# Row norms that go to every partition through memory, in place of matmuls that spread them

## The chip, the cores and the metric

The program runs on the 8 cores of one Trainium2 chip. Each core has a TensorE (PE), a VectorE (DVE), a ScalarE (ACT), a GpSimd (POOL) and a SyncE (SP) that issues the loads; they work side by side and wait for each other through semaphores. All 16 transfer (DMA) engines of a core serve all its queues. The metric is the device time of one launch, in microseconds, of the slowest core; lower is better.

## The reference

One layer in float32 over x of 4096 rows of 512: causal linear attention with rms-normed input, then a feed-forward part with ternary weights, each added to its input and layer-normed.

```
xn = x * rsqrt(mean(x*x, -1) + eps)
q, k, v = silu(xn Wq^T), silu(xn Wk^T), silu(xn Wv^T);  g = sigmoid(xn Wg^T)
kv = 0                                   # 512 x 512, carried from block to block
for each block of rows:  o = tril(q k^T) v + q kv;   kv += k^T v
x = layernorm(x + (o * g) Wp^T)
x = layernorm(x + (silu(x U^T) * (x G^T)) D^T)     # U, G, D: round(W / mean|W|) clipped to -1..1, times mean|W|
```

The row norm, rsqrt(mean(x*x) + eps), is a number per row of x. Where the rows of x lie along the free dimension (x transposed, 128 features on the partitions), that number has to be there on every partition, one value per column.

## The kernel before

Each core owns 512 rows (four tiles of 128) and computes the state kv of all rows before them itself, from up to 28 chunks of 128 rows (zeros where there are fewer). Nothing is exchanged between cores. Float32 products are made of three float32r passes of a high and a low part (`passes`, L493 to 497), so a 128x512x128 product is 3 matmuls.

Chunks 0 to 3 are projected directly (`early`), chunks 4 and 5 by `project`; chunks 6 to 27 go in eleven pairs q = 1 to 11 (`pair(q)`, L573 to 606). A pair's keys and values, a 2 by 2 block product, are computed with seven block products of Winograd's kind, which PE issues in the order P1, P2, P6, P7, P5, P3, P4. Between them stand the products of the pair before that add to the state (`add_to_state`, 12 matmuls a chunk). So a pair is 42 + 24 = 66 matmuls. The sums of x blocks that this needs mix rows of two chunks, so x has to be multiplied with its row norms first.

What stands around a pair's norms, for pair q + 1 while PE works on pair q:

- ACT squares and sums the rows of x (`square_x`, L880) for pair q + 2; POOL makes the norms of the pair's two chunks from that, 128 x 2 numbers (`rms_of`, L1365 and L1367, in `norms_of`). POOL also makes `norm`, the norm held above a floor, and `rest` = rms / norm (L1375, L1377, L1379).
- PE spreads `norm` (`spread_norms`, L546 to 559): two 128x128 matmuls of a broadcast column against an identity, into the PSUM bank of the Y product, behind P2 of pair q.
- DVE multiplies the transposed x with them (`scale_x`, L1088), forms the four sums of blocks (`combine_x`, L1102 to 1107), and makes low parts (`low_x` L1112, `low_combined` L1117). ACT makes the high parts (`split_x` L898, `split_combined` L903), and keeps copies of a bank between the products that share it (`keep`, L873), on which P5, P3 and later products wait. The silu of the four results uses `rest` as its scale (`silu_of`, L855).
- DVE and ACT run their lists strictly in order: `scale_x(q + 1)` stands behind the first sum of pair q (`add_up(q, K_A)`, L1132) on DVE, and `split_x(q + 1)` ahead of `keep(q, "P6")` on ACT.

POOL's list (L1350 to 1423): in the first 50 us it also combines the key and value weights into t_raw (L1386 to L1393) and casts them into `w_t` (L1396, four casts), which DVE splits (`low_t`, L1123). Behind `norms_of(4)` and behind `norms_of(9)` stands one cross-partition sum each (`partition_all_reduce`, L1406) with a load of library code ahead of it and one behind it. Their results are the thresholds of the ternary weights (`thresholds`, on DVE in the passes q = 3 and q = 8). After the pairs POOL makes the norms of the own rows (`rms_own`, L1410). PE spreads them, four 128x128 float32 products (L681), DVE copies them to `rms_row` (L1227), and `scale_bank` (L1061) multiplies the projections k, q and g of the own rows with `rms_row`. `rms_row` lies on the buffer `magnitudes`, which ACT's last sum of |W| (L910, counted by `abs_done`) must have left.

## Time and profile before

| | |
|---|---|
| median of 3 runs | 397.02 us (396.99 to 398.73) |
| the profiled execution | 397.12 us, span of its slowest core (core 1) 395.4 us |
| spans of the eight cores | 394.4 to 395.4 us |
| granted clock of TensorE, mean | 0.997 to 1.000 of full speed (the 2.4 GHz level) |
| PE busy | 388.9 us, 98% of the span |
| PEld, DVE, ACT, POOL busy | 75%, 65%, 56%, 19% |
| transfers | 41.24 MB, 104 GB/s over the span; up to 320 GB/s in the first 40 us |

The span is counted from the first to the last instruction of a core; the launch takes 1.7 us more than it. All times below are microseconds from the start of the span of core 1. The views to read are: the waits of PE (is it ever idle), the chain that ended last (what the end follows from), and the timelines of POOL, DVE, ACT and PE in the same stretch, for the room between the moment when a norm is ready and the one when it is needed.

### The profile page before, as it was taken

What the parts mean: (1) busy time and instruction counts of PE and PEld (TensorE: products, weight loads), DVE (VectorE), ACT (ScalarE), POOL (GpSimd) and SP (SyncE); (2) the same over time, 40 slices, a digit from 0 to 9 for tenths busy, and PEclk for the clock granted to TensorE, in tenths of its full rate; (3) what the DMA queues carried; (4) which work ended last, traced back from release to release, by engine and by line L of the source; (5) the groups of instructions that cost most, each with busy time, mean ns of one, the idle gap of its engine ahead of it and who ended that gap; (6) DMA issues with size and microseconds to landing.
All of it is one profiled execution on the core that took longest, in us unless ns stands there. A gap on an engine that the chain in (4) does not pass through costs nothing.

```text
span 395.4 us, 5183 instructions; the slowest of 8 cores (394.4 to 395.4 us)
## 1 busy us (share of the span) xinstructions
PE 388.9 (98%) x1902; PEld 298.0 (75%) x1902; DVE 258.6 (65%) x377; ACT 222.3 (56%) x387; POOL 74.4 (19%) x97
## 2 busy tenths in 40 slices
PE   8999999999999999999999999999999999999995
PEld 7888878888888888888888888889887844444443
DVE  2557994769888886889875669895526432224463
ACT  4579588787777688667569536445212432223300
POOL 1078921303404403134001000000003100000011
PEclk9999999999999999999999999999999999999998
DMA  8999632802665535053080732540000000000011
GB/s 201 276 265 320 216 87 83 254 4 57 220 187 174 161 113 154 2 168 97 2 264 15 232 129 65 154 154 2 0 2 0 2 0 2 1 2 0 0 55 53
DMA packets 12410, 41.24 MB, mean 104 GB/s; under 512 B 1376, under 2 KB 1632, under 8 KB 12256
## 3 DMA queue, kind: packets, MB, share of 16 engines
q1 hardware_dynamic: 12384, 40.90, 34.0%
q8 instruction: 15, 0.25, 0.2%
q14 instruction: 11, 0.09, 0.1%
HBM read 39.85 MB, written 1.05 MB: 103 GB/s over the span
## 4 chain that ended last, share of the span: by engine, by line
PE 91%; DVE 3%; issue 3%; ACT 2%; POOLq 0%; POOL 0%; DVEq 0%; ACTq 0%
PE work L496 43%; PE state L496 21%; PE state L741 14%; PE work L748 5%; PE work L516 3%; PE state L516 3%; PE state L650 1%; DVE kv_parts L1073 1%; ACT t L830 1%; DVE w_t L1123 1%; PE work L714 1%; PE work L557 0%; ACT rows L880 0%; DVE x_raw L1088 0%; PE work L681 0%
## 5 line engine op out<-in xcount | busy, mean ns | idle before, releaser
L496 PE MATMUL state<-kv_parts 128*128 128x512 f32 x336 | 83.2, 391 | 0.0
L496 PEld LDWEIGHTS state<-kv_parts 128*128 128x128 f32 x336 | 62.3, 188 | 12.6
L1073 DVE TENSOR_TENSOR kv_parts<-t,kv_parts 128x512 fp32r<-128x512 f32 x56 | 46.0, 827 | 21.2 <-ACT kv_parts L862 17.5
L741 PE MATMUL state<-yT,codes 128*128 128x512 f16 (+1 forms) x352 | 57.4, 321 | 0.0
L741 PEld LDWEIGHTS state<-yT,codes 128*128 128x128 fp8e4 x352 | 29.2, 98 | 26.3
L855 ACT ACTIVATE t<-t,rest 128x512 f32<-128x512 f32 x33 | 23.8, 720 | 22.4 <-DVE t L1132 22.4
L496 PE MATMUL work<-w_t,x_odd 128*128 128x512 f32 x144 | 35.6, 389 | 0.0
L496 PE MATMUL work<-w_kv,x_even 128*128 128x512 f32 x138 | 33.5, 390 | 0.0
L496 PEld LDWEIGHTS work<-w_t,x_odd 128*128 128x128 f32 x144 | 27.0, 188 | 5.6
L1315 DVE SCALAR_TENSOR_TENSOR h<-silu_u,ffn_scale,state 128x512 f32<-128x512 f32 x16 | 12.0, 747 | 29.5 <-PE state L741 27.5
L496 PEld LDWEIGHTS work<-w_kv,x_even 128*128 128x128 f32 x138 | 25.8, 188 | 5.3
L496 PE MATMUL work<-w_t,x_even 128*128 128x512 f32 x120 | 29.6, 389 | 0.0
L862 ACT ACTIVATE kv_parts<-t 128x512 fp32r<-128x512 f32 x44 | 27.7, 630 | 1.1
L748 PE MATMUL work<-codes,hT 128*128 128x512 fp8e4 (+1 forms) x128 | 27.4, 366 | 0.0
L496 PE MATMUL work<-w_kv,x_odd 128*128 128x512 f32 x108 | 26.6, 390 | 0.4 <-DVE x_odd L1112 0.4
L496 PEld LDWEIGHTS work<-w_t,x_even 128*128 128x128 f32 x120 | 22.5, 188 | 4.7
L1365 POOL TENSOR_SCALAR ssq<-ssq 128x2 f32<-128x2 f32 (+1 forms) x13 | 6.4, 494 | 101.6 <-ACT rows L880 87.1
L1029 ACT ACTIVATE hT<-h 128x512 f16<-128x512 f32 x16 | 10.1, 629 | 27.4 <-DVE h L1315 27.4
L496 PEld LDWEIGHTS work<-w_kv,x_odd 128*128 128x128 f32 x108 | 20.2, 188 | 5.0 <-DVE x_odd L1112 0.9
L1132 DVE TENSOR_TENSOR t<-work,of_p_p 128x512 f32<-128x512 f32 x22 | 15.1, 687 | 12.3 <-ACT of_p_p L873 12.3
L748 PEld LDWEIGHTS work<-codes,hT 128*128 128x128 f16 x128 | 12.5, 98 | 13.5
L873 ACT ACTIVATE of_p_p<-work 128x512 f32<-128x512 f32 x22 | 12.9, 588 | 13.5 <-PE work L496 13.5
(165 smaller groups left out, 655.4 us busy)
## 6 DMA issues: line engine op xcount, KB each, us to landing
rows<-x_rows SPq DMA_DIRECT2D x14, 512.0 KB, 8.1
x_raw<-x_pairs SPq DMA_DIRECT2D x12, 512.0 KB, 7.8
stage_r<-w_ffn SPq DMA_DIRECT2D x10, 512.0 KB, 8.4
stage_e<-w_ffn SPq DMA_DIRECT2D x8, 512.0 KB, 6.9
stage_s<-w_ffn SPq DMA_DIRECT2D x8, 512.0 KB, 5.9
late<-w_late SPq DMA_DIRECT2D x6, 512.0 KB, 5.8
stage_c<-w_ffn SPq DMA_DIRECT2D x6, 512.0 KB, 4.6
raw_vk<-w_vk SPq DMA_DIRECT2D x8, 256.0 KB, 7.2
```

Of the source, the lines that this page charges most:

```text
L496: mm = pe.matmul(dst, lhs(a), rhs(b), start=start and n == 0, stop=stop and n == 2, skip_group_check=True)
L516: mm = pe.matmul(bank((kind, t))[:], x_early[:, a, k, t * P:(t + 1) * P], w_kv[:, n, b, k, :], start=k == 0 and (a, b) == PARTS[0], stop=k ...
L741: mm = pe.matmul(dst[:, cols], codes[:, which * ET + t, k * P:(k + 1) * P], yT[:, part, k, cols], start=part == 0 and k == 0, stop=part == ...
L748: mm = pe.matmul(dst, hT[:, part, t, tt * P:(tt + 1) * P], codes[:, 2 * ET + t, cols], start=t == 0 and part == 0, stop=t == ET - 1 and pa ...
L855: act.activation(slot32(use), src, ACT.Silu, scale=rest[:, use[1]:use[1] + 1]).then_inc(quarter_silu, 1)
L862: act.activation(parts_of(use, 0), slot32(use), ACT.Copy).then_inc(hi_ready, 1)
L873: act.activation(dst[:], bank_y(q)[:], ACT.Copy).then_inc(snapshot_taken, 1)
L1029: act.activation(hT[:, 0, t, :], h32[:], ACT.Copy).then_inc(hhi_ready, 1)
L1073: dve.tensor_tensor(parts_of(use, 1), slot32(use)[:, 0:cols], parts_of(use, 0).bitcast(F32), ALU.subtract).then_inc(lo_ready, 1)
L1132: dve.tensor_tensor(slot32(use), src[:], kept[:], ALU.add).then_inc(quarter_added, 1)
L1315: dve.scalar_tensor_tensor(out=h32[:], in0=silu_u[:, t % 2, :], scalar=ffn_scale[:, 1:2], in1=state[2 + t % 2][:], op0=ALU.mult, op1=ALU.m ...
L1365: pool.tensor_scalar(ssq[:, cols], ssq[:, cols], 1.0 / D, RMS_EPS, ALU.mult, ALU.add).then_inc(rms_eps_ready, 1)
```

## The change

The norms no longer go through PE. For each pair, POOL's queue stores the 128 x 2 norms to a small tensor in memory, waits for that store to land (`norms_stored`), and loads them back on all 128 partitions, 256 numbers each, into one of two slots of `norm_rows`. `scale_x` waits for that load and reads `norm_rows` (SBUF) where it read the PSUM bank. `norm`, `rest`, the floor and the identity in float32r go, with their three POOL instructions a pair, and the silu has no scale. The own rows' norms go the same way, 512 numbers into `rms_row`, once `abs_done` allows it; PE's four products and DVE's copy go. The ring of banks for the own rows begins with k now. The waits for the Y bank, formerly in `spread_norms`, stand ahead of P1.

```diff
-        def spread_norms(q):
-            pe.wait_ge(norm_ready, q)
-            pe.wait_ge(ident_ready, 1)
...
-            for n, c in enumerate(chunks_of(q)):
-                mm = pe.matmul(norm_bank(q)[:, n * P:(n + 1) * P], norm[:, c:c + 1].broadcast_to((P, P)), ident_r[:], start=n == 0,
-                               stop=True, skip_group_check=True)
-            mm.then_inc(norms_spread, 1)
...
             pe.wait_ge(x_scaled, q)
+            if q <= 2:
+                pe.wait_ge(bank_read, ORDER_ROWS["pv", FIRST + q - 1])
+            else:
+                pe.wait_ge(quarter_silu, quarter(q - 2, V_A))
             multiply(q, bank_y(q), A11, k_rows(0))
...
-            if q + 1 < PAIRS:
-                spread_norms(q + 1)
...
-        for t in range(TT):
-            mm = pe.matmul(bank(("n", 0))[:, t * P:(t + 1) * P], rms_own[:, t:t + 1].broadcast_to((P, P)), ident[:], start=t == 0,
-                           stop=True, skip_group_check=True)
-        mm.then_inc(row_spread, 1)
...
-            act.activation(slot32(use), src, ACT.Silu, scale=rest[:, use[1]:use[1] + 1]).then_inc(quarter_silu, 1)
+            act.activation(slot32(use), src, ACT.Silu).then_inc(quarter_silu, 1)
...
-            dve.wait_ge(norms_spread, q)
+            dve.wait_ge(norms_spread[q % X_SLOTS], 16 * ((q + 1) // X_SLOTS))
             raw = x_raw[:, q % X_SLOTS]
-            norms = norm_bank(q)[:, 0:2 * P].rearrange("p (c t) -> p c t", c=2).unsqueeze(2).broadcast_to((P, 2, KT, P))
+            norms = norm_rows[:, q % X_SLOTS].rearrange("p (c t) -> p c t", c=2).unsqueeze(2).broadcast_to((P, 2, KT, P))
             dve.tensor_tensor(raw, raw, norms, ALU.mult).then_inc(x_scaled, 1)
...
-        dve.wait_ge(row_spread, 1)
-        dve.tensor_copy(rms_row[:], bank(("n", 0))[:]).then_inc(rms_row_ready, 1)
-        dve.wait_ge(rms_row_ready, 1)
+        dve.wait_ge(rms_row_ready, 16)
...
-            pool.tensor_scalar(norm[:, cols], rms[:, cols], NORM_FLOOR, None, ALU.max).then_inc(norm_ready, 1)
-            pool.wait_ge(norm_ready, q)
-            pool.tensor_tensor(rest[:, cols], norm[:, cols].bitcast(F32), minus_one[:], ALU.pow).then_inc(inverse_ready, 1)
-            pool.wait_ge(inverse_ready, q)
-            pool.tensor_tensor(rest[:, cols], rest[:, cols], rms[:, cols], ALU.mult).then_inc(rest_ready, 1)
+            pool.dma_start(norms[q].rearrange("c p -> p c"), rms[:, cols], allow_slow_non_contiguous=True).then_inc(norms_stored, 16)
+
+        def spread_norms(q):
+            pool.wait_ge(norms_stored, 16 * q)
+            if q > X_SLOTS:
+                pool.wait_ge(x_scaled, q - X_SLOTS)
+            src = norms[q].rearrange("c p -> (c p)").unsqueeze(0).broadcast_to((P, 2 * P))
+            pool.dma_start(norm_rows[:, q % X_SLOTS], src).then_inc(norms_spread[q % X_SLOTS], 16)
...
             pool.tensor_tensor(t4, bottom[0], t2, ALU.subtract).then_inc(traw_ready, 1)
+            spread_norms(1)
             pool.wait_ge(traw_ready, 4)
...
             norms_of(q)
+            spread_norms(q)
             for m in SUMMED_IN:
...
+        pool.wait_ge(rms_own_ready, 1)
+        pool.dma_start(norms_own.rearrange("c p -> p c"), rms_own[:], allow_slow_non_contiguous=True).then_inc(rms_own_stored, 16)
+        pool.wait_ge(rms_own_stored, 16)
+        pool.wait_ge(abs_done, PIECES)
+        pool.dma_start(rms_row[:], norms_own.rearrange("c p -> (c p)").unsqueeze(0).broadcast_to((P, OWN))).then_inc(rms_row_ready, 16)
```

How it moves instructions. First POOL's list where the weights are combined and cast (line numbers of the new kernel are lower: its L1336 and L1338 are the L1365 and L1367 of before, L1368 and L1372 are L1393 and L1396). Before:

```order
L1365 TENSOR_SCALAR ssq<-ssq 128x2 [waits ssq_ready]
L1367 TENSOR_TENSOR rms<-ssq,minus_half 128x2 [waits rms_eps_ready]
L1375 TENSOR_SCALAR norm<-rms 128x2 [waits rms_ready]
L1377 TENSOR_TENSOR rest<-norm,minus_one 128x2 [waits norm_ready]
L1379 TENSOR_TENSOR rest<-rest,rms 128x2 [waits inverse_ready]
L1393 TENSOR_TENSOR t_raw<-raw_vk,t_raw 128x1024 [waits traw_ready]
L1396 CAST w_t<-t_raw 128x1024 [waits traw_ready]
```

And in the changed kernel:

```order
L1336 TENSOR_SCALAR ssq<-ssq 128x2 [waits ssq_ready]
L1338 TENSOR_TENSOR rms<-ssq,minus_half 128x2 [waits rms_eps_ready]
L1346 DMA norms<-rms 128x2x1 [waits rms_ready]
L1368 TENSOR_TENSOR t_raw<-raw_vk,t_raw 128x1024 [waits traw_ready]
L1354 DMA norm_rows<-norms 128x256 [waits norms_stored]
L1372 CAST w_t<-t_raw 128x1024 [waits traw_ready]
```

The casts of w_t now stand behind a transfer issue that waits for the store of the norms.

POOL's list around a cross-partition sum, from the norms of one pair to those of the next (the ISA rows without a tile are the loads of library code). Before:

```order
L1379 TENSOR_TENSOR rest<-rest,rms 128x2 [waits inverse_ready]
L1406 ISA
L1406 ISA msum_all<-msum 128x1 [waits msum_ready]
L1365 ISA
L1365 TENSOR_SCALAR ssq<-ssq 128x2 [waits ssq_ready]
```

And in the changed kernel:

```order
L1346 DMA norms<-rms 128x2x1 [waits rms_ready]
L1354 DMA norm_rows<-norms 128x256 [waits x_scaled,norms_stored]
L1382 ISA
L1382 ISA msum_all<-msum 128x1 [waits msum_ready]
L1336 ISA
L1336 TENSOR_SCALAR ssq<-ssq 128x2 [waits ssq_ready]
```

The code load of L1406, the sum and the code load behind it now stand behind the wait for the store of the pair before.

PE's list where the pairs end and the own rows begin. Before:

```order
L496 MATMUL work<-w_t,x_odd 128x512 x5
L681 MATMUL work<-ident,rms_own 128x128 [waits quarter_silu,rms_own_ready]
L681 MATMUL work<-ident,rms_own 128x128 x3
L496 MATMUL work<-x_own,w_kv 128x512 [waits quarter_added,latelo_ready]
```

And in the changed kernel:

```order
L491 MATMUL work<-x_own,w_kv 128x512 [waits quarter_silu,latelo_ready]
L491 MATMUL work<-x_own,w_kv 128x512 x11
```

The first product of the own rows follows P4 of the last pair directly, and still waits for the low parts of x_own (`latelo_ready`).

## Rows read from the trace of the kernel before

**Rows 1.** Waits of PE: waiting line, releaser, us in total, times, longest

```profile
PE work L496 <- DVE x_odd L1112: 0.4, 1, 0.4
```

**Rows 2.** Chain that ended last: start us, us, what

```profile
175.12 0.17 PE work L557 x2
175.29 2.80 PE state L496 x12
...
205.55 2.72 PE state L496 x12
...
217.79 0.89 PE work L681 x8
```

**Rows 3.** Timeline of POOL, early: start us, us, line, operation, count, idle before

```profile
35.11 0.70 POOL L1367 TENSOR_TENSOR rms<-ssq,minus_half 128x2 f32<-128x2 f32 x1
...
40.21 6.78 POOL L1396 CAST w_t<-t_raw 128x1024 fp32r<-128x1024 f32 x4
```

**Rows 4.** Timeline of POOL, the last cast alone

```profile
44.96 2.03 POOL L1396 CAST w_t<-t_raw 128x1024 fp32r<-128x1024 f32 x1
```

**Rows 5.** Timeline of DVE, early

```profile
42.05 4.03 DVE L1123 TENSOR_TENSOR w_t<-t_raw,w_t 128x1024 fp32r<-128x1024 f32 x2
46.01 1.21 DVE L1088 TENSOR_TENSOR x_raw<-x_raw,work 128x1024 f32<-128x1024 f32 x1
...
50.27 1.22 DVE L1123 TENSOR_TENSOR w_t<-t_raw,w_t 128x1024 fp32r<-128x1024 f32 x1
```

**Rows 6.** Timeline of POOL around the first cross-partition sum

```profile
74.09 1.47 POOL L1367 TENSOR_TENSOR rms<-ssq,minus_half 128x2 f32<-128x2 f32 x1
...
90.45 0.18 POOL L1365 TENSOR_SCALAR ssq<-ssq 128x2 f32<-128x2 f32 x1 [7.48 <-issue]
90.71 1.26 POOL L1367 TENSOR_TENSOR rms<-ssq,minus_half 128x2 f32<-128x2 f32 x1
```

**Rows 7.** Timeline of POOL around the second cross-partition sum

```profile
150.16 1.47 POOL L1367 TENSOR_TENSOR rms<-ssq,minus_half 128x2 f32<-128x2 f32 x1
...
159.06 0.40 POOL L1406 PARTITION_ALL_REDUCE msum_all<-msum  x1 [6.08 <-issue]
166.48 0.30 POOL L1365 TENSOR_SCALAR ssq<-ssq 128x2 f32<-128x2 f32 x1 [7.01 <-issue]
166.86 1.79 POOL L1367 TENSOR_TENSOR rms<-ssq,minus_half 128x2 f32<-128x2 f32 x1
```

**Rows 8.** Timeline of DVE: scale_x of pairs 5 and 10

```profile
100.69 1.21 DVE L1088 TENSOR_TENSOR x_raw<-x_raw,work 128x1024 f32<-128x1024 f32 x1
...
176.39 1.21 DVE L1088 TENSOR_TENSOR x_raw<-x_raw,work 128x1024 f32<-128x1024 f32 x1
```

**Rows 9.** Timeline of ACT in pair 4: split_x(5) and the copy behind P6

```profile
103.39 0.83 ACT L898 ACTIVATE x_odd<-x_raw 128x768 fp32r<-128x768 f32 x1
104.12 0.57 ACT L873 ACTIVATE of_p<-work 128x512 f32<-128x512 f32 x1
```

**Rows 10.** Timeline of PE in pair 4: P5

```profile
105.27 1.52 PE L496 MATMUL work<-w_t,x_even 128*128 128x512 f32 x6
```

**Rows 11.** Transfers: what, queue, count, KB each, us from issue to landing; end

```profile
out<-y SPq DMA_DIRECT2D x1, 64.0 KB, 1.8
```

**Rows 12.** The same, 148 to 160 us

```profile
x_raw<-x_pairs SPq DMA_DIRECT2D x1, 512.0 KB, 4.7
```

**Rows 13.** The same, 30 to 46 us

```profile
rows<-x_rows SPq DMA_DIRECT2D x1, 512.0 KB, 9.7
```

**Rows 14.** Timeline of SP: one issue of a load

```profile
66.41 0.33 SPq L424 DMA_DIRECT2D stage_s<-w_ffn  x1
```

**Rows 15.** Timeline of DVE where the own rows begin

```profile
216.97 1.23 DVE L1052 TENSOR_TENSOR x_own<-late,x_own 128x1024 fp32r<-128x1024 f32 x1 [1.44 <-ACT x_own L806]
...
221.59 0.68 DVE L1227 COPY rms_row<-work 128x512 f32<-128x512 f32 x1
```

**Rows 16.** Timeline of POOL where the own rows begin

```profile
212.41 1.01 POOL L1410 TENSOR_TENSOR rms_own<-ssq_own,minus_half 128x4 f32<-128x4 f32 x1
```

More of the change, by code:

```diff
@@ L51 @@
 LN_EPS = 1e-5
-NORM_FLOOR = 1e-30
 QUANT_EPS = 1e-8
@@ L85 @@
 ORDER_COLUMNS = {use: n + 1 for n, use in enumerate(BY_COLUMNS)}
-OWN_RING = [("n", 0)] + OWNED
+OWN_RING = OWNED
 ORDER_OWN = {use: n for n, use in enumerate(OWN_RING)}
@@ L207, in build @@
     minus_half = sb("minus_half", [P, FIRST], F32)
-    minus_one = sb("minus_one", [P, 2], F32)
-    norm = sb("norm", [P, PREFIX], F32R)
-    rest = sb("rest", [P, PREFIX], F32)
-    ident_r = sb("ident_r", [P, P], F32R)
+    norm_rows = sb("norm_rows", [P, X_SLOTS, 2 * P], F32)
     ssq = sb("ssq", [P, PREFIX], F32)
@@ L280, in build @@
     LAST_BANKS = (work[TT - 1], state[0])
+    norms = nc.dram_tensor("norms", (PAIRS, 2, P), F32, kind="Internal").ap()
+    norms_own = nc.dram_tensor("norms_own", (TT, P), F32, kind="Internal").ap()
     def x_parts(q):
@@ L312, in bank_y @@
         return work[1] if q % 2 else work[3]
-    def norm_bank(q):
-        return bank_y(q)
     def slot32(use):
@@ L346, in build @@
     traw_ready, thi_ready, tlo_ready = sem("traw_ready"), sem("thi_ready"), sem("tlo_ready")
-    norm_ready, rest_ready, norms_spread, inverse_ready, ident_ready = (sem(n) for n in ("norm_ready", "rest_ready", "norms_spread", "inverse_ready", "ident_ready"))
+    norms_stored = sem("norms_stored")
+    norms_spread = [sem(f"norms_spread{s}") for s in range(X_SLOTS)]
     x_scaled, combined = sem("x_scaled"), sem("combined")
@@ L354, in build @@
     whi_ready, wlo_ready, latehi_ready, latelo_ready = (sem(n) for n in ("whi_ready", "wlo_ready", "latehi_ready", "latelo_ready"))
-    ssq_own_ready, ms_own_ready, rms_own_ready, row_spread, rms_row_ready = (
-        sem(n) for n in ("ssq_own_ready", "ms_own_ready", "rms_own_ready", "row_spread", "rms_row_ready"))
+    ssq_own_ready, ms_own_ready, rms_own_ready, rms_own_stored, rms_row_ready = (
+        sem(n) for n in ("ssq_own_ready", "ms_own_ready", "rms_own_ready", "rms_own_stored", "rms_row_ready"))
     bank_full, bank_read, bank_scaled, function_done = (sem(n) for n in ("bank_full", "bank_read", "bank_scaled", "function_done"))
@@ L376, in wait_bank_read @@
     def wait_bank_read(engine, use):
-        if use[0] == "n":
-            engine.wait_ge(rms_row_ready, 1)
-        elif scaled(use):
+        if scaled(use):
             engine.wait_ge(bank_scaled, ORDER_COLUMNS[use])
@@ L670, in _ @@
         add_to_state(1)
-        spread_norms(1)
         project("pv", V_, b)
@@ L676, in _ @@
             pair(q)
-        pe.wait_ge(rms_own_ready, 1)
-        free_bank(("n", 0))
-        for t in range(TT):
-            mm = pe.matmul(bank(("n", 0))[:, t * P:(t + 1) * P], rms_own[:, t:t + 1].broadcast_to((P, P)), ident[:], start=t == 0,
-                           stop=True, skip_group_check=True)
-        mm.then_inc(row_spread, 1)
         pe.wait_ge(latelo_ready, WQ)
@@ L846, in silu_of @@
             use = quarters(q)[which]
-            act.wait_ge(rest_ready, q)
             if which == V_A:
@@ L1172, in _ @@
         dve.memset(minus_half[:], -0.5).then_inc(consts_ready, 1)
-        dve.memset(minus_one[:], -1.0).then_inc(consts_ready, 1)
         for k in range(KT):
@@ L1359, in _ @@
                            channel_multiplier=-1).then_inc(consts_ready, 1)
-        pool.wait_ge(consts_ready, 4)
+        pool.wait_ge(consts_ready, 3)
         def rms_of(first, last, done):
@@ L1396, in combine_weights @@
                 pool.tensor_copy(w_t[:, 0, n], t_raw[:, n]).then_inc(thi_ready, 1)
-        pool.tensor_copy(ident_r[:], ident[:]).then_inc(ident_ready, 1)
         rms_of(0, FIRST, 1)
```

6 lines of the change are left out of this document (removed).

## Prediction

> **What bounds the kernel now.** I read the waits of PE first. PE waits for another engine's data once, 0.4 us, at the first product of pair 1, for DVE's low part of x [rows 1]; apart from its start it is never idle. Then the chain that ended last [rows 2]: it is PE's own list nearly everywhere, so the removed matmuls are time on the path, and the question is whether anything that replaces them arrives too late for PE. For that I read the timelines of POOL, DVE and ACT side by side: when norms are ready, when scale_x starts, and what behind it PE needs first.
>
> **What is removed.** A spread for one pair is 0.17 us in the chain, and the 12 state matmuls behind it take 2.80 us [rows 2], where the same 12 without a spread ahead, in the last pair, take 2.72 us (205.55, same group). So a spread costs 0.25 us. There are eleven. The one for pair 1 lies ahead of the only place where PE waits for DVE, and is worth nothing there. The ten others lie in a list that never waits: 10 x 0.25 = 2.50 us. The four float32 products of the own rows take 0.89 us, from 217.79 [rows 2]. Behind them the first k product needs the low part of x_own, which DVE ends at 216.97 + 1.23 = 218.20 [rows 15], 0.41 us after PE comes to that place; the trace lets neighbouring instructions overlap by up to 0.1 us. I take a wait of 0.35 us, so 0.55 of the 0.89 us is gained (bounds 0.48 and 0.89). Sum of gains: 3.05 us. The silu without a scale and scale_x with a second SBUF operand I cost at nothing by themselves: low_t, the same size with both inputs in SBUF, takes 1.22 us undisturbed against 1.21 us for scale_x [rows 5].
>
> **What is added: two transfers in a row.** No transfer of POOL's queue is in this trace. I need two prices. From issue to landing: at least 1.8 us, a 64 KB store on idle transfer engines [rows 11]; at most, outside of the first 50 us, the 4.7 us of a 512 KB load beside one other [rows 12]. I take 3.4 us, about the middle, since the store is 256 pieces of 4 bytes and the load 128 of 1 KB. In the first 50 us, with the queues full, a 512 KB load lands after 9.7 us [rows 13]; for small ones I take 4.2 us. POOL's own time for an issue: SP takes 0.33 us [rows 14], and the slowest operation of POOL on two columns 1.79 us [rows 7]; I take 1.2 us. Call X the time from the finished norms to the load being issued, which is how long POOL's list is held, and L the time to the landed rows. X = 3.4 + 1.2 = 4.6 us, L = 2 x 3.4 = 6.8 us; bounds 2.1 and 3.6, or 6.5 and 9.4 us; neither can be below nothing, as both are time that POOL or DVE waits.
>
> **An ordinary pair hides it.** Norms of pair 9 are ready at 150.16 + 1.47 = 151.63 [rows 7], and scale_x(9) runs one pair ahead of scale_x(10), at about 176.39 - 15.21 = 161.2 [rows 8], since a pair is 66 matmuls of 2.72/12 us and the 0.25. That is 9.5 us of room, and L is 6.8. Cost nothing; without that cover it would cost the excess at every one of some seven pairs.
>
> **How late scale_x may be.** In pair 4, scale_x(5) ends at 101.90, and ACT comes to split_x(5) at 103.39 [rows 8, 9]: 1.49 us of room. The copy behind P6 stands behind it on ACT and ends at 104.69; P5 needs it and starts at 105.27 [rows 9, 10]: 0.58 us. Together 2.07, less the 0.25 us by which PE now comes earlier to P5: 1.8 us. Beyond that PE stops.
>
> **The two pairs behind a cross-partition sum.** There POOL's list holds a code load, the sum and a second code load between one pair's norms and the next, and X is now ahead of them. Pair 5: norms of pair 4 ready at 75.56 [rows 6], + X + 6.08 (code load) + 0.40 (sum) [rows 7] + 7.48 (code load) + 1.52 (from 90.45 to the norms at 91.97) [rows 6] + L = 91.04 + 11.4 = 102.44. Needed at 100.69 [rows 8], 0.50 earlier since PE gains 0.25 in each of two pairs: 100.19. Late by 2.25, over the room by 0.45 us. Pair 10: 151.63 + 4.6 + 6.08 + 0.40 + 7.01 + 2.17 (166.48 to 168.65) + 6.8 = 178.69 [rows 7], needed at 175.89 [rows 8]; late by 2.8, over by 1.0 us. Whoever waits there: DVE stands at scale_x with add_up, the low parts and the coding of weights behind it, ACT at split_x with the copy behind P6 behind it, PE at P5. DVE catches up in the idle stretches of the pair.
>
> **The first pair.** POOL's list has the four casts behind the issue of the load. The norms of pair 1 are ready at 35.81 and the casts begin at 40.21 [rows 3]; the three dropped instructions leave that room. With 4.2 us for the store and 1.2 for the issue they begin at 41.2, 1.0 us later. DVE's low_t follows cast by cast: its two take 4.03 us for 2 x 1.22 us of work, since they alternate with the casts, and scale_x ran at 46.01 in 1.21 us while the last cast, 44.96 to 46.99, was still going [rows 4, 5]. That scale_x read PSUM; the new one has two SBUF inputs like low_t. I take that it waits for the last cast to end, up to 1.0 us, and that 0.6 us comes back because one subtraction that stands between two casts today now falls in POOL's wait. Sum: 1.4 us, all of it on the path, as PE already waits for this chain.
>
> The Trainium skill's page "SBUF — State Buffer" (section "SBUF: two separate sides") says why: a DVE operation with two SBUF inputs and a GpSimd operation that reads SBUF exclude each other for a whole instruction. By that rule the new scale_x is held until the last cast ends; if only the rows of the PSUM operand held, the first pair would cost 0.4 instead of 1.4 us. The trace agrees where low_t took 2.0 us beside a cast and 1.22 without one.
>
> **Own rows.** rms_own is ready at 213.42 [rows 16]; with 6.8 us and some 0.6 for 256 KB, rms_row lands at about 220.8. DVE asks for it at 221.59 [rows 15], about when it lands, and the copy of 0.68 us goes. Even 5 us later it would cost little: the bank of the first k product is wanted again only after three more products and two state chunks, 13.6 us (5 x 2.72).
>
> **The sum.** Against the profiled execution, 397.12 us (0.1 over the median of 397.02): - 2.50 - 0.55 + 1.4 + 0.45 + 1.0 = 396.92. The forecast is 396.9 us: about no change, a gain on PE that is given back at three places.
>
> **Rivals.**
> 1. *All is hidden.* If a transfer takes 3.0 us or less from issue to landing, X + L is at most 3 x 3.0 + 1.2 = 10.2, and neither sum's pair stops PE (10.95 and 10.4 are the points). The first pair then costs 0 to 0.8 us. 397.12 - 3.05 + 0.5 = 394.6; with no cost at all 394.1. For it: the 1.8 us of a store on idle engines [rows 11]. Against it: bulk loads run in most of these stretches.
> 2. *The chain through POOL is too long.* At 4.7 us a transfer, X = 5.9, L = 9.4, X + L = 15.3: pair 5 stops PE by 4.35 us, pair 10 by 4.9, the first pair costs 2 to 2.5: 397.12 - 3.05 + 4.35 + 4.9 + 2.2 = 405.5. It is one mechanism, POOL's list held by its own store, and it decides from 3.8 us a transfer (X + L = 12.6: 1.65 + 2.2 + 1.4 against 3.05, 399.3). For it: 4-byte pieces written by a queue that runs on POOL, 4.7 us for loads in the same stretch [rows 12], eight cores of which the slowest counts. Against it: neither transfer is large.
> 3. *The matmuls cost less than they show*, because other waits take their place. PE's list has no other wait [rows 1]; then 397 plus whatever the first pair costs. It is inside the forecast's range and gets no chance of its own.
>
> The first rival is also what a page gives: the Trainium skill, "DMA: Bandwidth & Descriptors" (section "Anatomy of one DMA — SWDGE (gpsimd) path"), has about 2.0 us fixed for a DMA of GpSimd's queue plus its bytes at 436 GB/s, an estimate of 2.0 us for the store and 2.3 for the load, so X + L would be under the points named in rival 1. No run here shows such a transfer yet.
>
> **How the numbers follow.** Forecast (3.1 to 3.8 us a transfer, 395.0 to 399.3 with the first pair between 0.4 and 2): 0.38. All hidden: 0.30. Too long: 0.32. What a measurement of this kernel can tell from no change is about 0.5%, 2 us: 395.0 and 399.0. Most of the hidden case (0.26 of 0.30) is under 395.0; of the forecast's case 0.03 falls over 399.0. Faster 0.27, same 0.39, slower 0.34. The range reaches to the end of the hidden case, 394.0, and to the far bound of the long one, 405.0; outside stay transfers over 4.7 us with a first pair held by full queues, and gains over the sum. The forecast's own range is 395.0 to 399.3.
>
> **What the profile after would show.** Waits of PE: a wait for x_odd or x_scaled at pair 1 of 1 to 2 us (the first pair's step), and waits for the copies L873 in pairs 4 and 9 only (the sums' step). Timeline of POOL: issue at 35.9, second issue some 3.4 us or more later, casts from 41. The issue rows: the landing of both kinds. Pairs without a stop 14.96 us apart. Wrong would be: stops in every pair (L over 11), casts held for much longer than 1 us, or transfers that land in 2 us.

## The result and the profile after

The changed kernel takes **558.71 us** (median of 4 runs, 555.48 to 560.98), the kernel before 397.2 us beside it: 1.405 times the time, 95% interval 1.398 to 1.412. The forecast was 396.9 us with a range of 394.0 to 405.0. It missed by 162 us, and on the slow side. In some executions of any of these kernels the cores of one die, or of both, run at a lower granted clock and take some per cent longer; where a time below is one of those, its clock or the range of the runs stands beside it.

The head of the page and the chain that ended last, of the slowest core:

```profile
span 556.9 us, 5076 instructions; the slowest of 8 cores (552.3 to 556.9 us)
PE 408.4 (73%) x1872; PEld 308.1 (55%) x1872; DVE 257.7 (46%) x375; ACT 219.9 (39%) x387; POOL 57.3 (10%) x87
PEclk9999585979875969797987569998699999999999
...
PE 40%; DMA 39%; issue 11%; ACT 5%; POOL 3%; DVE 2%; POOLq 0%; SPq 0%; DVEq 0%; ACTq 0%
```

Before, the chain was PE's own list [rows 2]; now PE is 40% of it and transfers are 39%. The same chain, one piece after the other (start, us, what), for the norms of pairs 2 and 4:

```profile
62.42 18.74 DMA norms<-rms
...
81.45 10.13 DMA norm_rows<-norms
91.67 1.24 DVE x_raw L1062
...
107.72 1.33 ACT rows L854 x4
...
110.42 18.06 DMA norms<-rms
```

Read it as a ring. The store of pair 2's norms takes 18.7 us, their load 10.1, scale_x follows. Behind scale_x stand ACT's split_x and its copy behind P6, then some 10 us of PE's products and the sums on DVE; the squares of the rows for pair 4 (107.72) come last in ACT's list. POOL makes pair 4's norms of them, and the store of these begins. Two pairs take 110.42 - 62.42 = 48.0 us, where they took about 2 x 15.2.

The waits (waiting line, releaser: us in total, times, longest), where before there was one of 0.4 us [rows 1]:

```profile
POOL norm_rows L1354 <- DMA norms<-rms: 212.5, 11, 24.5
DVE x_raw L1062 <- DMA norm_rows<-norms: 134.3, 10, 33.2
PE work L491 <- ACT of_p L847: 113.0, 9, 31.3
ACT x_even L872 <- DVE x_raw L1062: 74.6, 5, 31.9
ACT x_odd L872 <- DVE x_raw L1062: 67.2, 5, 21.5
DVE w_q L1026 <- DMA rms_row<-norms_own: 22.3, 1, 22.3
PE work L491 <- DVE x_odd L1086: 17.6, 1, 17.6
POOL rms_row L1391 <- DMA norms_own<-rms_own: 17.0, 1, 17.0
PE work L491 <- DVE t L1035: 10.8, 1, 10.8
```

PE's stops are 17.6 us at pair 1, 113.0 in nine pairs at the copy behind P6, and 10.8 at the own rows: 141.4 us. PE is busy for 408.4 us instead of 388.9 although 30 matmuls fewer are in its list, so the matmuls that stayed became slower, by the 19.5 us and by what the removed ones took. Together 160.9; less the 0.4 of before, 160.5 of the 161.5 us between the spans of 556.9 and 395.4.

The timeline of POOL where pair 1's norms go out, which answers to [rows 3], and where the own rows' go out [rows 16]:

```profile
35.70 1.02 POOL L1346 DMA_DIRECT2D norms<-rms  x1 [0.31 <-POOL rms L1338]
...
54.75 0.59 POOL L1354 DMA_DIRECT2D norm_rows<-norms  x1 [15.58 <-DMA norms<-rms]
55.34 3.99 POOL L1372 CAST w_t<-t_raw 128x1024 fp32r<-128x1024 f32 x4
...
360.91 0.83 POOL L1388 DMA_DIRECT2D norms_own<-rms_own  x1 [0.29 <-POOL rms_own L1386]
378.71 0.56 POOL L1391 DMA_DIRECT2D rms_row<-norms_own  x1 [16.97 <-DMA norms_own<-rms_own]
```

An issue costs POOL 0.6 to 1.0 us. On this core the store lands some 18 us later, for 1 KB as for 2 KB. The casts begin at 55.3 instead of 40.2.

What else moves while a store is under way is in the table by stretch (us, busy time of PE, PEld, DVE, ACT and POOL with their instructions, PE's granted clock, share of the transfer engines, GB/s). The store of pair 2 was issued at 62.42 and released POOL at 81.45:

```profile
63.90:80.00 16.10, 10.91 (x39) 8.54 (x39) 7.92 (x12) 9.31 (x17) 0.00 (x0) 0.78 0.74 9
```

The transfer engines are busy for 74% of the stretch and move 9 GB/s.

### The profile page after: what moved, and what is told of

Same layout as the page of the kernel before. It is cut to its first block, busy times and chain, and to the rows that moved or that the text cites. A ratio compares the mean times of both kernels' runs of the same rounds, so it can differ in the third digit from the quotient of the medians.

```text
span 556.9 us, 5076 instructions; the slowest of 8 cores (552.3 to 556.9 us)
## 1 busy us (share of the span) xinstructions
PE 408.4 (73%) x1872; PEld 308.1 (55%) x1872; DVE 257.7 (46%) x375; ACT 219.9 (39%) x387; POOL 57.3 (10%) x87
## 4 chain that ended last, share of the span: by engine, by line
PE 40%; DMA 39%; issue 11%; ACT 5%; POOL 3%; DVE 2%; POOLq 0%; SPq 0%; DVEq 0%; ACTq 0%
DMA norms<-rms 25%; PE work L491 16%; PE state L716 10%; DMA norm_rows<-norms 8%; PE state L491 6%; PE work L723 4%; DMA norms_own<-rms_own 3%; DMA rms_row<-norms_own 2%; PE work L511 2%; PE state L511 1%; ACT rows L854 1%; POOL rms L1338 1%; DVE x_raw L1062 1%; ACT t L805 1%; POOL w_t L1372 1%
## 5 line engine op out<-in xcount | busy, mean ns | idle before, releaser
L491 PE MATMUL work<-w_t,x_odd 128*128 128x512 f32 x144 | 42.1, 441 | 69.9 <-ACT of_p L847 69.9
L491 PE MATMUL state<-kv_parts 128*128 128x512 f32 x336 | 87.4, 406 | 0.0
L491 PEld LDWEIGHTS state<-kv_parts 128*128 128x128 f32 x336 | 68.0, 202 | 15.5
L1062 DVE TENSOR_TENSOR x_raw<-x_raw,norm_rows 128x1024 f32<-128x1024 f32 x11 | 13.5, 1224 | 134.3 <-DMA norm_rows<-norms 134.3
L491 PE MATMUL work<-w_t,x_even 128*128 128x512 f32 x120 | 35.3, 442 | 43.2 <-ACT of_p L847 43.2
L1047 DVE TENSOR_TENSOR kv_parts<-t,kv_parts 128x512 fp32r<-128x512 f32 x56 | 45.5, 820 | 17.7 <-ACT kv_parts L836 14.8
L491 PE MATMUL work<-w_kv,x_odd 128*128 128x512 f32 x108 | 28.3, 410 | 17.6 <-DVE x_odd L1086 17.6
L872 ACT ACTIVATE x_even<-x_raw 128x768 fp32r<-128x768 f32 x5 | 4.2, 843 | 74.6 <-DVE x_raw L1062 74.6
L872 ACT ACTIVATE x_odd<-x_raw 128x768 fp32r<-128x768 f32 x6 | 5.0, 840 | 67.2 <-DVE x_raw L1062 67.2
L829 ACT ACTIVATE t<-t 128x512 f32<-128x512 f32 x33 | 20.7, 629 | 26.2 <-DVE t L1106 24.8
L1354 POOL DMA_DIRECT2D norm_rows<-norms x11 | 6.3, 575 | 212.5 <-DMA norms<-rms 212.5
L491 PE MATMUL work<-w_kv,x_own 128*128 128x512 f32 x48 | 13.8, 456 | 10.8 <-DVE t L1035 10.8
## 6 DMA issues: line engine op xcount, KB each, us to landing
stage_r<-w_ffn SPq DMA_DIRECT2D x10, 512.0 KB, 10.8
```

The lines of the kernel that those rows point to most:

```text
L491: mm = pe.matmul(dst, lhs(a), rhs(b), start=start and n == 0, stop=stop and n == 2, skip_group_check=True)
L829: act.activation(slot32(use), src, ACT.Silu).then_inc(quarter_silu, 1)
L872: act.activation(x_parts(q)[:, 0, 0:3, :], x_raw[:, q % X_SLOTS].rearrange("p c k t -> p (c k t)")[:, 0:3 * HALF], ACT.Copy).then_inc(xhi_ ...
L1047: dve.tensor_tensor(parts_of(use, 1), slot32(use)[:, 0:cols], parts_of(use, 0).bitcast(F32), ALU.subtract).then_inc(lo_ready, 1)
L1062: dve.tensor_tensor(raw, raw, norms, ALU.mult).then_inc(x_scaled, 1)
L1354: pool.dma_start(norm_rows[:, q % X_SLOTS], src).then_inc(norms_spread[q % X_SLOTS], 16)
```

## Experiments

The experiments ran on other chips than the runs above; there some cores, mostly four of the eight, are granted a clock of 0.92 in the kernel before too (416.8 us instead of 394.5), so before takes 418.5 to 418.9 us. So whole times are compared with before on the same chip, and landings and stops, unless said otherwise, are read on core 3, whose clock in before is 1.0 and whose span is 394 to 397 us, mostly 394 to 395. In all of them, as above, the eight cores store at about the same time; what one core's store costs alone was not tried.

### 1. The own rows alone

The kernel before with the own rows' part of the change.

```
+        pool.dma_start(norms_own.rearrange("c p -> p c"), rms_own[:], ...).then_inc(rms_own_stored, 16)
+        pool.wait_ge(rms_own_stored, 16)
+        pool.dma_start(rms_row[:], norms_own... .broadcast_to((P, OWN))).then_inc(rms_row_ready, 16)
```

> The kernel before, with the own rows' norms alone sent through memory (512 numbers, one store, one load, behind the pairs). My theory now: a store of 4-byte pieces from POOL's queue takes some 17 us to land wherever it stands, so this one part costs about what the changed kernel's trace shows at the own rows, 10.8 us of PE standing still, plus some matmuls at a lower clock, less the 0.9 us of the four products: 405 to 410 us. Rival, that the slowness belongs to the pairs alone (the first 330 us with bulk loads under way, the two slots): then the own rows' transfers land in 2 to 5 us and the time is 396 to 397 us.

Measured: 455.8 us against 418.5, with a clock down to 0.85 on two to four of the cores in each run, so the whole time says little. Cores 2 and 3, at 0.98 to 0.99, took 405.0 to 407.8 us in all three runs, as expected, and the one new stop of core 3 is at the k banks. Transfers (what, queue, count, KB each, median us to landing) and PE's wait:

```profile
rms_row<-norms_own POOLq DMA_DIRECT2D x1, 256.0 KB, 9.9
norms_own<-rms_own POOLq DMA_DIRECT2D x1, 2.0 KB, 18.0
...
PE work L496 <- DVE t L1055: 9.1, 1, 9.1
```

So the own rows by themselves stop PE by 9 us, near the 10.8 of the changed kernel. The prediction had this part at no cost.

### 2. Is it the load that reads one row for everyone?

Two kernels: the pairs' load takes 128 different rows, with the store kept; and no store of the pairs' norms at all, with the load of one row for all partitions kept. In both the pairs are scaled by other numbers.

```
-            src = norms[q].rearrange("c p -> (c p)").unsqueeze(0).broadcast_to((P, 2 * P))
+            src = x_own_rows[:, q % TT, 0:2 * P]
```

> The changed kernel, but the load of a pair's 256 numbers reads 128 different rows of 1 KB of an input, not one row 128 times; the store and the wait for it stay (the output is not the layer's). Theory A, the store's landing is the large part and the load is slow because every partition reads the same kilobyte: the store still takes 17 to 20 us, the load falls from 9.2 us (median) to 2 to 4 us, and the time falls from 559 to 480 to 510 us. Rival, the load is slow because it is a transfer of POOL's queue beside bulk loads: it stays near 9 us and the time within 2% of 559 us.

```
-            pool.dma_start(norms[q].rearrange("c p -> p c"), rms[:, cols], ...).then_inc(norms_stored, 16)
-            pool.wait_ge(norms_stored, 16 * q)
-            src = norms[q].rearrange("c p -> (c p)").unsqueeze(0).broadcast_to((P, 2 * P))
+            src = x_own_rows[0, q % TT, 0:2 * P].unsqueeze(0).broadcast_to((P, 2 * P))
```

> The changed kernel without the store of a pair's norms and without the wait for it; the load still reads one row of 1 KB 128 times, from an input (the output is not the layer's); the own rows as in the changed kernel. Theory A, the store of 4-byte pieces holds POOL and holds up all reads of memory while it lands: the pairs lose all their stops, bulk loads go back to 4 to 8 us, and what stays over 395 us is the own rows' stop, so 405 to 412 us. Rival, the load on one row is the real trouble (its packets took 1.3 us, not 0.16): stops in each pair stay, time over 450 us.

Measured: 539.4 us with other rows (one run, at a clock of 0.80 to 0.93), more than the 480 to 510 expected. The store still lands after 16.2 us, PE stops for 67.2 us in nine pairs, and the load takes 7.3 us (11.8 on this core in the changed kernel), not 2 to 4. Without the store 451.8 us (431.5 to 465.7; in the profiled run of 431.5 all cores are at 0.91 to 0.92), more than the 405 to 412 expected, at that clock; the load of one row for all lands after 3.6 us, and of PE's stops at the pairs 1.0 us is left, at pair 1:

```profile
PE work L491 <- DVE t L1035: 8.8, 1, 8.8
```

The 8.8 us are the own rows, whose store was left in. Reading one row for everyone is not what is slow: it takes 3.6 us without the store, and reading 128 rows takes 7.3 with it. The store is the cause.

### 3. What makes the store slow: how closely its pieces lie

The norms' column is stored as one piece of 4 B for each partition and chunk; in the changed kernel sixteen such pieces fill 64 B of memory. Four kernels move them apart, or pack them otherwise. The pairs' norms 64 B apart, with the load from an input row:

```
-    norms = nc.dram_tensor("norms", (PAIRS, 2, P), F32, kind="Internal").ap()
+    norms = nc.dram_tensor("norms", (PAIRS, 2, P, 16), F32, kind="Internal").ap()
...
+            pool.dma_start(norms[q][:, :, 0].rearrange("c p -> p c"), rms[:, cols], ...)
```

> The changed kernel, but each of a pair's 256 numbers is stored 64 bytes from the next, still 256 pieces of 4 bytes from POOL's queue; the load reads one row of an input, as in the run without a store (the output is not the layer's). Theory A, writes of 4 bytes that fall into the same 64 bytes of memory wait for each other, 16 of them at about 1.1 us: the store lands in 2 to 4 us, the pairs lose their stops, and the time is that of the run without a store plus at most 5 us. Theory B, it is the number of pieces (256 x 0.07 us): the store still takes 17 to 20 us and the time stays over 500 us. Theory C, any store to memory is slow while loads run: the same as B.

The same 16 B apart, `(PAIRS, 2, P, 4)`:

> The changed kernel with the pairs' norms 16 B apart in memory, so that four pieces of 4 B share 64 B (16 in the changed kernel, 1 in the run with 64 B apart), and with the pairs' load taken from a row of an input, so the pairs are scaled by other numbers. Theory A (pieces that fall into the same 64 B wait for one another, about 1.0 us each: from 3.6 us with one to about 18.5 us with sixteen): the store lands after about 6.6 us, and the whole takes 425 to 450 us. Rival B (any neighbour in the same 64 B puts the whole store on the slow path): 15 us or more, over 500 us. Rival C (64 B is not the unit, pieces 16 B apart are free of one another): 3.6 us, as with 64 B apart.

The complete kernel with both tensors ordered by row, so `norms` is `(PAIRS, P, 2)` with pieces of 8 B and `norms_own` is `(P, TT)` with pieces of 16 B; scale_x and scale_bank read them with a stride:

> The changed kernel, complete, with the norms in memory ordered by row and then by chunk: 128 pieces of 8 B for a pair (eight to 64 B) and 128 pieces of 16 B for the own rows (four to 64 B). Theory A: the pairs' store lands after 3.6 + 7 x 1.0 = 10.6 us and the own rows' after 6.6 us; a pair's chain is then about 16 us against the 11.3 us that it has, so PE stops some 4 to 6 us a pair, and the whole takes 440 to 465 us. Rival D (the time goes by the number of pieces): 9 us for a pair, and for the own rows, with a quarter of the 512 pieces, 4 to 5 us. Rival E (a fixed time for a store whose pieces are under 64 B): 17 us or more for both.

And both tensors 64 B apart, both loads from input rows:

> The changed kernel with the pairs' and the own rows' norms 64 B apart in memory, and both loads taken from rows of an input, so both are scaled by other numbers; the stores and the waits for them stay. Theory A: both stores land after 3.6 us, the own rows' chain takes 9 us instead of 32 and no longer stops PE, the granted clock stays up, and the whole takes 398 to 410 us (stops left at pair 1 and at the two pairs behind a cross-partition sum). Rival F (the own store is slow for its 512 pieces, whatever their distance): it still lands after 15 us or more and PE stops some 9 us there.

The issue rows of core 3: of the changed kernel,

```profile
rms_row<-norms_own POOLq DMA_DIRECT2D x1, 256.0 KB, 23.7
...
norms<-rms POOLq DMA_DIRECT2D x11, 1.0 KB, 17.9
...
norms_own<-rms_own POOLq DMA_DIRECT2D x1, 2.0 KB, 9.3
```

of the run with 8 B and 16 B pieces,

```profile
norms<-rms POOLq DMA_DIRECT2D x11, 1.0 KB, 7.8
norms_own<-rms_own POOLq DMA_DIRECT2D x1, 2.0 KB, 4.4
```

of the one with 16 B between the pairs' norms,

```profile
norms<-rms POOLq DMA_DIRECT2D x11, 1.0 KB, 4.5
```

and of the one with everything 64 B apart:

```profile
norms<-rms POOLq DMA_DIRECT2D x11, 1.0 KB, 3.6
norms_own<-rms_own POOLq DMA_DIRECT2D x1, 2.0 KB, 2.3
```

| pieces in one 64 B | store of | pieces | landing on core 3, us | on all cores |
|---|---|---|---|---|
| 16 (4 B) | pairs | 256 | 17.9 | 15.2 to 20.2 |
| 16 (4 B) | own rows | 512 | 9.3 | 9.3 to 17.7 |
| 8 (8 B) | pairs | 128 | 7.8 | 6.6 to 8.8 |
| 4 (4 B, 16 apart) | pairs | 256 | 4.5 | 3.1 to 5.0 |
| 4 (16 B) | own rows | 128 | 4.4 | 2.2 to 4.4 |
| 1 (4 B, 64 apart) | pairs | 256 | 3.6 | 3.2 to 3.8 |
| 1 (4 B, 64 apart) | own rows | 512 | 2.3 | 2.3 to 2.6 |

The pairs' numbers are medians of eleven stores, those of the own rows single ones. The landing goes by how many pieces share 64 B and not by how many there are: 256 pieces take 17.9, 4.5 or 3.6 us as they lie closer or farther apart, and 512 of them 64 B apart 2.3. Divided by the pieces in one 64 B, the pairs' landing is 1.0 to 1.1 us from four pieces upwards. Theory A's formula (3.6 us and 1.0 more for each further one) was wrong in between, 6.6 and 10.6 against 4.5 and 7.8, so the two parts do not add up; why is not shown. Nor do these runs tell what the unit is: only how densely the pieces lie was changed, and 32 B, 64 B or anything up to 1 KB would order the rows in the same way.

For the own rows of the changed kernel the landing is not the whole price. On four cores the store landed after 9.3 to 12.1 us, and the load behind it took 21 to 24 us (core 3 above); on the other four it landed after 17.5 to 17.7, and the load took 11 to 13. Together they take 29 to 34 us on every core, and 6 to 9 with everything 64 B apart, where the load reads an input row. So the store seems to hold up what follows even after it has landed by its semaphore.

The times are 450.1 (pairs 64 B apart, one run, clock 0.90 to 0.92) and 460.2 us (16 B, clock down to 0.85, over the 425 to 450 expected). Both keep the own rows' stop of 9 us, and on core 3 a stop at pair 1 and two in later pairs, 13.2 us in the first and 21.3 in the second. The kernel ordered by row takes 460.7 us against 418.9, ratio 1.097 (1.092 to 1.101), where a store of 7.8 us is still too long and PE stops for 38.3 us in five pairs. With everything 64 B apart **419.2 us against 418.9, ratio 1.001 (0.998 to 1.004)**: with its stores spread and its loads taken from input rows the changed kernel costs the slowest cores nothing (398 to 410 us was expected, for cores at full clock). It is not a finished kernel: its loads would have to gather numbers that lie 64 B apart, and what that costs was not tried.

### 4. The same again, for the cores at full clock

> The same kernel as the one with all norms 64 B apart, on another chip, since on the first one half of the cores ran at a granted clock of 0.92 in the kernel before too, which can hide a late chain. On cores at full clock it should again be 10 to 16 us longer than the kernel before (stops of some 11 us and a lower clock after them, less the 2.5 to 3 us of products that are gone); so if all cores of this chip run at full clock, 405 to 412 us against 397. If the 3.5 us stores cost nothing anywhere: 394 to 399 us.

Measured: 420.4 us against 418.6, ratio 1.0035 (1.0013 to 1.0058). In the profiled executions on both chips the cores that have 0.92 stay at 415 to 419 us, as before, while those at 1.0 go from 394.5 to between 407.6 and 412.7 us. So "the same" holds only for cores whose slower matmuls leave the chain more room: core 5 of the first, at 0.92, stops for 3.0 us in one pair. Core 3 of the first of the two, 407.6 us:

```profile
PE work L491 <- ACT of_p L847: 6.7, 2, 4.8
PE work L491 <- DVE x_odd L1086: 4.1, 1, 4.1
```

These are the three places that the prediction named: the two pairs behind a cross-partition sum (4.8 and 1.9 us, where it had 0.45 and 1.0) and pair 1 (4.1, where it had 1.4; before has no such stop on this core). In the pair behind the first sum POOL waited for 6.1 us behind the issue, 7.0 in all, beside bulk loads of 281 GB/s:

```profile
100.51 0.90 POOL L1346 DMA_DIRECT2D norms<-rms  x1 [0.30 <-POOL rms L1338]
107.48 0.59 POOL L1354 DMA_DIRECT2D norm_rows<-x_own_rows  x1 [6.06 <-DMA norms<-rms]
```

```profile
107.00:115.00 8.00, 3.17 (x11) 2.29 (x10) 4.13 (x7) 2.38 (x3) 2.88 (x5) 0.74 0.20 48
115.00:128.00 13.00, 13.00 (x54) 10.61 (x53) 11.16 (x17) 9.08 (x18) 0.00 (x0) 0.90 0.60 209
```

The second fence is the table by stretch: PE stops around 110 us, and in the 13 us after it, in which it is busy throughout, its granted clock is 0.90 on the mean, part of the stretch at the lower level of 1.2 GHz. Core 3 is 13.0 us longer than in before (407.6 and 394.6); its stops explain 10.8, the removed products take 3 off, so some 5 us are the clock. PE's busy time says the same, 390.3 us against 388.4 although 3 us of products went. At the lower level PE was busy for 10.6 us, in three stretches that begin within the stops or just behind them; half of that, 5.3 us, is an estimate of what they cost, and less the 1.95 us of growth it leaves 3.3 us for the products, near the 3.05 of the prediction.

At pair 1 the store was slow as well, beside loads that keep the transfer engines busy throughout (314 GB/s):

```profile
42.05 0.59 POOL L1354 DMA_DIRECT2D norm_rows<-x_own_rows  x1 [3.68 <-DMA norms<-rms]
42.64 4.00 POOL L1372 CAST w_t<-t_raw 128x1024 fp32r<-128x1024 f32 x4
```

It was issued at 34.89, 7.2 us before the load, and the casts begin 3.3 us later than in before on this core (39.33).

### 5. Does the slow store hold up the others?

The kernel before, complete, with the eleven slow stores added and nothing waiting for them but POOL's list ahead of the own rows:

```
+            pool.dma_start(norms[q].rearrange("c p -> p c"), rms[:, cols], ...).then_inc(norms_stored, 16)
```

> The kernel before, complete, with the changed kernel's eleven stores of the pairs' norms added and nothing that waits for them, but GpSimd's own list ahead of the own rows; the products still spread the norms. It asks what such a store does to the others. Theory J (while its pieces queue for the same 64 B, every load from memory is held up too, as the changed kernel's stretch with busy transfer engines and 9 GB/s suggests): the loads of x_raw, 7.8 us in the kernel before, land after 11 us or more, some come too late for PE, and the kernel is 2% or more slower than before. Rival K (the store is slow for itself alone): x_raw lands as before within 1 us, PE has no new stop, and the time agrees with that of before within 0.5%.

Measured: 456.1 us (438.2 to 468.0, clock down to 0.86) against 418.8. The lowest, with 0.91 to 0.97 on all cores, is 4.6% over before. The cores with a clock of 1.0 in before, 394 to 395 us there, take 428.8 us or more in every run. Issue rows and waits, core 3:

```profile
rows<-x_rows SPq DMA_DIRECT2D x14, 512.0 KB, 19.0
x_raw<-x_pairs SPq DMA_DIRECT2D x12, 512.0 KB, 19.6
...
DVE x_raw L1091 <- DMA x_raw<-x_pairs: 30.5, 5, 11.2
PE work L499 <- ACT of_p L876: 19.7, 5, 8.8
PE work L560 <- POOL norm L1378: 6.0, 1, 6.0
PE work L560 <- ACT t L858: 5.8, 1, 5.8
```

The same issue rows of core 3 in the kernel before:

```profile
rows<-x_rows SPq DMA_DIRECT2D x14, 512.0 KB, 6.4
x_raw<-x_pairs SPq DMA_DIRECT2D x12, 512.0 KB, 7.1
```

Theory J holds. Stores of 1 KB in crowded pieces, for which no product waits, make the 512 KB loads land after 19 us instead of 7, DVE waits 30.5 us for them at scale_x, and the cores at full clock lose 34 us or more. The changed kernel pays for its stores twice: it waits for them, and they hold up everything that it reads.

### 6. The route through memory without crowded pieces, complete

To keep both layouts compact, VectorE turns the column of norms into rows ahead of the store, so that a chunk's norms go out in four pieces of 128 B.

```
+            dve.transpose(norm_t[:], norm32[:]).then_inc(norms_turned, 1)
...
+                pool.dma_start(norms[q, n].rearrange("(b i) -> b i", i=32), norm_t[n:P:32, :]).then_inc(norms_stored, 16)
```

> The changed kernel, complete, but VectorE first turns the column of norms into rows (a transposition in blocks of 32 x 32), so that each chunk's norms go to memory in four pieces of 128 B; two stores for a pair, four for the own rows; VectorE's wait for the own rows' load stands one subtraction later. Theory A: no store is slow any more, each lands within 2.5 us, the load within 4 us, the own rows no longer stop PE. The run with all norms 64 B apart, with stores of 3.5 us, had stops of some 7 us at the two pairs behind a cross-partition sum and 4 us at pair 1 on the cores at full clock, and the same time as before on the slowest cores: the same is expected here, within 2% of the kernel before, with stops of 6 to 12 us on cores at full clock. If the memory route itself (GpSimd's queue, the load on all partitions) were to blame for the changed kernel's time: over 5% slower than before.

Measured: 443.4 us against 418.6, ratio 1.063 (1.059 to 1.067), not the 2% expected. The stores were quick, and the own rows' stop is gone, but the chain was long for another reason (core 3):

```profile
norms<-norm_t POOLq DMA_DIRECT2D x22, 0.5 KB, 1.7
...
POOL norms L1370 <- DVE norm_t L1074: 76.1, 11, 12.1
DVE x_raw L1064 <- DMA norm_rows<-norms: 36.3, 8, 9.1
```

The transposition stood too late in DVE's list, POOL waited 6.9 us for it on average, and once scale_x is late, the ring of the first section makes the next pair's norms late too. Moved up:

```
+            if q + 2 < PAIRS:
+                turn_norms(q + 2)
             add_up(q, V_B)
```

> As the kernel that turns the norms first (443.4 us on a chip where before took 418.6), with VectorE's four kinds of transposition moved up to where the norms are ready: 3.6 us earlier for pair 1, 6 us for pair 2, 1.9 us for the others. Theory G (the late transposition, 6.9 us after the norms on average, is what that run lost; once one pair is late, the next one's squares of rows on ScalarE are late too, so the lateness is handed on): GpSimd's wait for the transposition falls from 76 us to under 45 us, PE's stops from 33 us to under 20, and the time to within 3% of the kernel before on the same chip. Rival H (the load of freshly stored norms, 5 to 7 us, is the main loss): under 2% is won against the run before this one, 433 us or more where before takes 418.6.

And that kernel with the load from an input row:

> As the kernel with the transpositions moved up, with the pairs' load taken from a row of an input instead of the norms just stored (so the pairs are scaled by other numbers); the stores and the waits for them stay. Rival H (a load that reads the same freshly stored 1 KB for all partitions is slower than one that reads the same row of an input): the load's landing falls from 5 to 7 us to 3.3 us, as in the run with all norms 64 B apart, and the time is 3% or more below that of the kernel with the transpositions moved up. Theory G alone: the landings differ only by how much else is being loaded at that moment, and the two times agree within 1.5%.

Measured: 424.5 us, ratio 1.014 (1.006 to 1.021), and 421.6 us, ratio 1.010 (1.002 to 1.019), both against 418.6. Waits of the first, core 3:

```profile
POOL norms L1371 <- DVE norm_t L1074: 26.8, 11, 8.5
PE work L493 <- DVE x_odd L1098: 5.4, 1, 5.4
PE work L493 <- ACT of_p L849: 4.5, 2, 4.0
PE work L493 <- DVE t L1118: 3.6, 2, 2.5
```

The wait for the transposition falls from 76.1 to 26.8 us and the time by 19 us: theory G. The load of norms just stored lands after 4.7 us, of an input row after 3.4; the two medians are 0.7% apart and their runs overlap, so rival H falls, though a difference of about 1 us a load stays. No kernel that takes the norms through memory beat the kernel before. One that keeps the products for pairs 1, 5 and 10 and takes memory for the others was not tried; at 0.25 us a spread, eight of them are worth 2 us, an estimate of the most that the pairs could win.

## Why the prediction was wrong, step by step

- **What bounds the kernel, and the gain.** That PE's list bounds it, and that any stop of PE is lost time, held. The gain of 3.05 us was never seen by itself; in the balance of the fourth experiment it comes out as 3.3.
- **The price of the store: the step that failed.** The prediction took 3.4 us, "at most ... 4.7 us" from a 512 KB load. It measured 17.9 us on core 3, 15.2 to 20.2 over the cores. Every bound was taken from transfers in long pieces, and the argument against the second rival, "neither transfer is large", was the wrong measure: how closely the pieces lie in memory sets the price, sixteen or one to 64 B, not the bytes. The mention of "4-byte pieces" in that rival was the right suspicion, without a price. A bound below was had from rows; above there was none, and the range should have said so. What the second rival describes, POOL's list held by its own store, is what happened, at nearly four times its price.
- **The Trainium skill's rule.** "DMA: Bandwidth & Descriptors" (section "Anatomy of one DMA — SWDGE (gpsimd) path") made an estimate of 2.0 us for the store. The traces come near it for stores whose pieces are not crowded (1.7 and 2.7 us in pieces of 128 B, 2.3 and 3.6 us 64 B apart) and contradict it by a factor of nine for the one here. The Trainium skill says on the same page (section "Specifications") that under 512 B a DMA engine reads, changes and writes back. Close pieces that wait for one another would fit that, but no run shows it happen; pieces of 4 B that lie apart, and are quick, show that smallness alone is not the price.
- **The load.** 3.4 us was right for an input row where no slow store runs: 3.3 to 3.7. For norms just stored it is 6.9 and 4.7 in the two kernels that turn them first. In the changed kernel it is 9.2 on the slowest core and up to 14.3, behind a store that holds up every load.
- **What the store does to others.** No step had it. The fifth experiment shows it alone: 34 us or more on the cores at full clock, with loads at 19 us.
- **POOL's issue** was taken at 1.2 us and is 0.6 to 1.0, on the safe side.
- **"An ordinary pair hides it."** The room of 9.5 us was read rightly, since 6.8 us of chain fit in it when the store takes 3.6 (no stop of an ordinary pair in the fourth experiment); 29 us don't. And the room was taken as fixed, while the norms' own start hangs on the scale_x before it, through ACT's list. Late once, late in all that follow.
- **The two sums' pairs.** Right in kind and place: PE stopped at the copy behind P6, with DVE at scale_x and ACT at split_x ahead of it. The size was off even with quick stores, 6.7 against 1.45 us on a core at full clock: in the larger of the two, 4.8 us, the store beside bulk loads held POOL for 7.0 us, where 3.4 was taken.
- **The first pair.** The chain is as described, and the store's price is what failed here too. With everything 64 B apart scale_x(1) of core 3 began at 48.78 instead of 45.13, 3.65 us later, where 1.4 was taken. 3.3 of these lie ahead of the casts: store and issue took 7.8 us, not 5.4. The rest of the chain, from the first cast to scale_x, takes 6.1 us against 5.8, although its order changed: the four casts ran back to back, in 4.00 us instead of 6.78, and the two low_t took 5.05 instead of 4.03. The casts had ended 2.1 us before scale_x began, so whether scale_x waits for a cast is not shown. In the changed kernel the first pair cost 17.6.
- **Own rows.** The room was read rightly: PE came to the bank of the first k product 13.4 us after DVE had begun to wait (13.6 predicted). The step missed by the price of the transfers: DVE waited for 22.3 us, and what the room does not cover, with the low part and scale_bank behind the wait, is PE's stop of 10.8.
- **The clock.** Left out of the forecast; PE's busy time rose by 19.5 us in the changed kernel although 3 us of products went.
- **The signs named beforehand.** "Stops in every pair (L over 11)" was named as what would show the price wrong; PE stopped in ten of the eleven.

## What to carry to other kernels

Before a column of 4-byte values goes to memory, count how many pieces fall into the same 64 B: sixteen cost 18 us here, one 3.6, and the store also holds up the loads beside it. Turn the column into rows on chip first, and early in the list of the engine that does it; where a spread of 0.25 us on PE does the same work, leave that. Price a small transfer by the traffic beside it as well: the same quick store took 3.6 us as a rule and some 7 beside full queues. And when a step is said to have room, ask whether its own start hangs on the step that it would delay.

## What was not expected of the hardware

- A store's price goes by how closely its pieces lie in memory: sixteen 4-byte pieces to 64 B land after some 18 us, one after 2.3 to 3.6, and 256 or 512 of them make no such difference.
- A store of 512 crowded pieces landed by its semaphore after 9.3 us, and the load behind it took 23.7; on cores where it landed after 17.5 the load took 11 to 13.
- While such a store is under way loads nearly stand still: 9 GB/s with transfer engines busy for 74% of 16 us; code is fetched late too, 12.5 us ahead of the norms behind the first sum on core 3 in the fifth experiment, where it was 6.7 us on that core before:

```profile
114.35 0.83 POOL L1368 TENSOR_SCALAR ssq<-ssq 128x2 f32<-128x2 f32 x1 [12.54 <-issue]
```

- A stop of PE costs more than its length: after one of 4.8 us the granted clock was 0.90 over the next 13 us of unbroken work, part of them at 1.2 GHz, and after one of 3.4 us on the second chip 0.87.
